# All engines' call orders, the iterations of some calls and the PSUM bank table of a four-layer kernel laid out anew

## The diff under test

The computation of every call is the same. What differs is where calls stand in the lists of TensorE, ScalarE, VectorE, GpSimd and SyncE, in which iteration some of them are made, which bank each tile uses, and that `b_k2_lo` (one 128 x 512 subtraction) runs on VectorE instead of GpSimd. On TensorE the last stretch of layer C's group moves by one iteration: `x1_T`, `c_v` and the second `c_attend` stand at the head of the next iteration, `ctx_T` stands in its group's own iteration, and `a_q` is made one iteration earlier. The diff of the bank table and of TensorE's list:

```diff
 BANK_ITEMS = {
-    "bank0": [["a_score1", 0], ["a_score5", 0], ["rough3", 1], ["hidden2", 2], ["c_score2", 1], ["c_o0", 1], ["c_v", 0]],
-    "bank1": [["c_o_T1", 2], ["q_T", 0], ["a_score2", 0], ["a_o", 0], ["rough4", 1], ["hidden4", 2], ["c_score5", 1]],
-    "bank2": [["v", 0], ["c_x_T", 1], ["hidden1", 2], ["a_o_T", 0], ["rough6", 1], ["c_score0", 1], ["hidden5", 2],
-        ["c_o_T0", 1]],
-    "bank3": [["c_y_T", 2], ["mix", 1], ["a_score3", 0], ["c_q", 1], ["rough5", 1], ["c_score3", 1], ["c_score6", 1],
-        ["ctx_T", -1]],
-    "bank4": [["k", 0], ["x3_T", 2], ["a_score7", 0], ["rough1", 1], ["max_T", 1], ["a_y_T", 0], ["c_score4", 1],
-        ["x1_T", 0], ["c_o1", 1]],
-    "bank5": [["key", 1], ["gate", 0], ["hidden0", 2], ["c_k", 0], ["c_score1", 1], ["a_out", 0], ["x_T", -1]],
-    "bank6": [["c_out", 2], ["k_T", 0], ["a_score6", 0], ["rough0", 1], ["rough7", 1], ["d_acc", 2]],
-    "bank7": [["q", 0], ["recept", 1], ["a_score0", 0], ["a_score4", 0], ["rough2", 1], ["hidden3", 2], ["c_score7", 1]],
+    "bank0": [["x1_T", 1], ["c_y_T", 2], ["recept", 1], ["a_score1", 0], ["a_score5", 0], ["rough0", 1], ["rough7", 1],
+        ["max_T", 1], ["hidden5", 2]],
+    "bank1": [["k", 0], ["gate", 0], ["hidden2", 2], ["c_score1", 1], ["c_o0", 1]],
+    "bank2": [["ctx_T", 0], ["mix", 1], ["a_score0", 0], ["a_score4", 0], ["rough3", 1], ["hidden3", 2], ["c_score2", 1],
+        ["a_y_T", 0], ["c_score6", 1]],
+    "bank3": [["c_o1", 2], ["hidden0", 2], ["a_score6", 0], ["d_acc", 2]],
+    "bank4": [["c_o_T1", 2], ["c_out", 2], ["a_score3", 0], ["c_x_T", 1], ["rough1", 1], ["rough6", 1], ["hidden4", 2],
+        ["c_score5", 1], ["c_o_T0", 1]],
+    "bank5": [["k_T", 0], ["a_score2", 0], ["a_o", 0], ["rough4", 1], ["x_T", -1], ["c_score4", 1], ["q", -1]],
+    "bank6": [["key", 1], ["v", 0], ["a_score7", 0], ["rough2", 1], ["rough5", 1], ["c_score0", 1], ["a_out", 0]],
+    "bank7": [["c_v", 1], ["q_T", 0], ["x3_T", 2], ["hidden1", 2], ["c_q", 1], ["a_o_T", 0], ["c_k", 0], ["c_score3", 1],
+        ["c_score7", 1]],
 }
...
@@ -870,44 +872,54 @@
                 u = group(k)
                 j = group(k - 1)
                 i = group(k - 2)
-                if u is not None:
-                    a_q(u)
+                if j is not None:
+                    x1_T(j)
+                if i is not None:
+                    c_attend(i, 1)
+                if j is not None:
+                    c_v(j)
+                if u is not None:
+                    ctx_T(u)
                 if i is not None:
                     c_o_T(i, 1)
                 if u is not None:
                     a_q_lo(u)
                 if j is not None:
+                    c_v_lo(j)
                     b_key(j)
                 if i is not None:
                     c_y_T(i)
-                if j is not None:
-                    b_key_lo(j)
                 if u is not None:
                     a_k(u)
                     a_k_lo(u)
+                if j is not None:
+                    b_key_lo(j)
                 if i is not None:
                     c_out(i)
                     c_out_lo(i)
-                if u is not None:
-                    a_q_T(u)
                 if j is not None:
                     b_recept(j)
                     b_recept_lo(j)
+                if u is not None:
+                    a_q_T(u)
+                    a_k_T(u)
+                if j is not None:
                     b_mix(j)
                     b_mix_lo(j)
                 if u is not None:
                     a_gate(u)
-                    a_k_T(u)
                     a_v(u)
+                if i is not None:
+                    x3_T(i)
+                if u is not None:
+                    a_scores(u, 0)
                     a_v_lo(u)
-                if i is not None:
-                    x3_T(i)
-                if u is not None:
                     a_gate_lo(u)
-                    a_scores(u, 0)
                 if i is not None:
                     d_hidden(i, 0)
                     d_hidden_lo(i, 0)
+                    d_hidden(i, 1)
+                    d_hidden_lo(i, 1)
                 if j is not None:
                     c_x_T(j)
                 if u is not None:
@@ -917,80 +929,68 @@
                     c_q(j)
                     c_q_lo(j)
                 if i is not None:
-                    d_hidden(i, 1)
-                    d_hidden_lo(i, 1)
-                if u is not None:
-                    a_attend(u, 1)
+                    d_hidden(i, 2)
                 if beginning(k, 1):
                     pe.wait_ge(sel_in, 16)
                     pe.wait_ge(dve_const, NDVE_CONST)
                 if j is not None:
                     c_rough(j, 0)
                 if u is not None:
-                    c_k(u)
-                    a_o_T(u)
-                if i is not None:
-                    d_hidden(i, 3)
-                if u is not None:
-                    c_k_lo(u)
-                if j is not None:
-                    c_rough(j, 1)
-                if i is not None:
-                    d_hidden(i, 2)
+                    a_attend(u, 1)
+                if i is not None:
                     d_hidden_lo(i, 2)
                     d_down(i, 0)
+                if u is not None:
+                    a_o_T(u)
+                if j is not None:
+                    c_rough(j, 1)
+                if i is not None:
                     d_down_lo(i, 0)
+                    d_hidden(i, 3)
                     d_down(i, 1)
+                if u is not None:
+                    c_k(u)
+                if i is not None:
                     d_hidden_lo(i, 3)
+                    d_down_lo(i, 1)
                     d_hidden(i, 4)
+                    d_hidden_lo(i, 4)
+                if u is not None:
+                    c_k_lo(u)
+                if i is not None:
+                    d_down(i, 2)
                 if j is not None:
                     c_max_T(j)
-                if i is not None:
-                    d_down_lo(i, 1)
+                if n is not None:
+                    x_T(n)
                 if j is not None:
                     c_scores(j, 0)
                     c_less_max(j, 0)
                 if i is not None:
-                    d_hidden_lo(i, 4)
-                    d_down(i, 2)
+                    d_hidden(i, 5)
+                    d_hidden_lo(i, 5)
                 if u is not None:
                     a_y_T(u)
                 if i is not None:
-                    d_hidden(i, 5)
                     d_down_lo(i, 2)
+                    d_down(i, 3)
+                    d_down_lo(i, 3)
                 if u is not None:
                     a_out(u)
                     a_out_lo(u)
-                if i is not None:
-                    d_hidden_lo(i, 5)
-                if j is not None:
-                    c_attend(j, 0)
+                if j is not None:
                     c_scores(j, 1)
                     c_less_max(j, 1)
-                if i is not None:
-                    d_down(i, 3)
-                    d_down_lo(i, 3)
+                    c_attend(j, 0)
+                if i is not None:
+                    d_down(i, 4)
+                    d_down_lo(i, 4)
+                    d_down(i, 5)
+                    d_down_lo(i, 5)
                 if n is not None:
-                    x_T(n)
-                if i is not None:
-                    d_down(i, 4)
+                    a_q(n)
                 if j is not None:
                     c_o_T(j, 0)
-                if i is not None:
-                    d_down_lo(i, 4)
-                if n is not None:
-                    ctx_T(n)
-                if i is not None:
-                    d_down(i, 5)
-                if u is not None:
-                    x1_T(u)
-                if i is not None:
-                    d_down_lo(i, 5)
-                if u is not None:
-                    c_v(u)
-                    c_v_lo(u)
-                if j is not None:
-                    c_attend(j, 1)
 
 
             pe.wait_ge(ident_in, 16)
```

Of the other engines, the lines that the text below speaks of (the rest are moves of the same kind):

```diff
 # VectorE
+            def b_k2_lo(u):
+                dve.wait_ge(*S["b_k2_hi"].after(u))
+                dve.tensor_tensor(flat(AB.y[:, 1]), AB.t1[:], raw(flat(AB.y[:, 0])), ALU.subtract).then_inc(S["b_k2_lo"].sem, 1)
...
 # GpSimd
-            def b_k2_lo(u):
-                pool.wait_ge(*S["b_k2_hi"].after(u))
-                pool.tensor_tensor(flat(AB.y[:, 1]), AB.t1[:], raw(flat(AB.y[:, 0])), ALU.subtract).then_inc(S["b_k2_lo"].sem, 1)
...
 # ScalarE
                 if j is not None:
+                    b_xs(j)
+                if i is not None:
+                    osb(i, "c_o1", CD.o_sb[1])
+                if j is not None:
+                    b_xk_hi(j)
```

More of the change, by code:

```diff
@@ L342, in body @@
                 n = group(k + 1)
+                u = group(k)
                 i = group(k - 2)
@@ L346, in body @@
                     load_ctx(n)
-                    mask(n)
```

(224 more changed lines are left out.)

4 lines of the change are left out of this document (1 added, 3 removed).

## The computation

```python
x = x + retention(layernorm(x), ctx, ctx)        # A: rotary q and k, decay mask, group norm, silu gate
x = x + channel_mix(layernorm(x))                # B: xk, xr from x and the token before; sigmoid(r) * (relu(k)**2 @ W_v)
x = x + cross_attention(layernorm(x), ctx, ctx)  # C: 16 heads, bias, mask, softmax
x = x + ffn(layernorm(x))                        # D: (silu(x @ wg.T) * (x @ wu.T)) @ wd.T, integer weights scaled by 1/127
```

## Baseline

| quantity | value |
|---|---|
| median of three runs | 1585.02 us (1582.53 to 1585.47) |
| profiled execution, its own time | 1586.83 us |
| its span on the core | 1584.9 us |
| TensorE matmuls busy | 1515.3 us (96%) |
| TensorE weight loads busy | 1408.6 us (89%) |
| VectorE busy | 1289.4 us (81%) |
| ScalarE busy | 946.1 us (60%) |
| GpSimd busy | 951.9 us (60%) |
| mean granted clock of TensorE | 0.978 |

### Its profile

The page is one execution under the profiler, slowest core; times in us unless marked ns, Lnnn a source line. Parts: engine busy times, 40 slices in busy tenths (PEclk is TensorE's granted clock), DMA queues, the critical chain, the costliest instruction groups (busy, mean ns, idle before and its releaser), DMA issues.

```text
span 1584.9 us, 51563 instructions
## 1 busy us (share of the span) xinstructions
PE 1515.3 (96%) x18178; PEld 1408.6 (89%) x18178; DVE 1289.4 (81%) x2745; ACT 946.1 (60%) x1811; POOL 951.9 (60%) x1642
## 2 busy tenths in 40 slices
PE   5689999999999999999999999999999999999986
PEld 4579999999999999999999999999999999999976
DVE  6668888888888888888888888888888888888852
ACT  4356665666656566666566665656666656666542
POOL 3545666666566666566666656666656666765642
PEclk8789999999999999999999999999999999999988
DMA  6000000000000000000000000000000000000000
GB/s 217 1 15 22 13 20 20 20 7 20 20 13 20 20 7 20 20 13 20 20 20 7 20 20 13 20 20 9 18 20 13 20 20 20 7 20 20 2 8 14
DMA packets 29500, 33.20 MB, mean 21 GB/s; under 512 B 2272, under 2 KB 27168, under 8 KB 29344
## 3 DMA queue, kind: packets, MB, share of 16 engines
q1 hardware_dynamic: 29472, 32.81, 6.3%
HBM read 24.42 MB, written 8.39 MB: 21 GB/s over the span
## 4 chain that ended last, share of the span: by engine, by line
PE 76%; POOL 9%; DVE 6%; ACT 4%; issue 3%; DMA 1%; POOLq 1%; SPq 1%; DVEq 0%; ACTq 0%
PE bank L428 18%; PE bank L412 13%; PE bank L435 9%; PE bank L445 8%; PE bank L419 5%; PE bank L791 4%; PE bank L590 4%; PE bank L855 3%; PE bank L459 3%; DVE ab_t L1425 2%; POOL gn_sq L1762 2%; PE bank L863 2%; PE bank L480 2%; POOL gn_var L1760 2%; POOL gn_rstd L1764 2%
## 5 line engine op out<-in xcount | busy, mean ns | idle before, releaser
L1771 POOL TENSOR_TENSOR h_lo<-cd_t,h_hi 128x256 fp32r<-128x256 f32 x192 | 152.9, 805 | 216.9 <-ACT h_hi L1162 216.9
L1147 ACT ACTIVATE cd_p<-bank,kcols 128x512 f32<-128x512 f32 x256 | 188.9, 779 | 19.7 <-PE bank L773 19.7
L1404 DVE TENSOR_TENSOR ab_p<-bank,decay 128x512 f32<-128x512 f32 x256 | 158.6, 681 | 20.7 <-PE bank L590 20.3
L1475 DVE TENSOR_REDUCE mx<-bank 128x4 f32<-128x512 f32 x256 | 158.9, 683 | 15.1 <-PE bank L731 12.2
L412 PE MATMUL bank<-cd_x_hi,d_gate_hi 128*128 128x256 f32 x384 | 112.6, 315 | 3.1 <-ACT cd_x_hi L1022 1.6
L1507 DVE SCALAR_TENSOR_TENSOR cd_t<-cd_t,bank 128x256 f32<-128x256 f32 x192 | 79.8, 416 | 39.8 <-ACT cd_t L1155 36.5
L1155 ACT ACTIVATE cd_t<-bank 128x256 f32<-128x256 f32 x192 | 72.9, 380 | 62.1 <-PE bank L419 62.0
L855 PE MATMUL bank<-d_down_hi,h_hi 128*128 128x256 f32 x384 | 108.2, 304 | 0.5 <-ACT h_hi L1162 0.5
L412 PE MATMUL bank<-cd_x_hi,d_up_lo 128*128 128x256 f32 x384 | 101.3, 285 | 0.0
L412 PE MATMUL bank<-cd_x_hi,d_up_hi 128*128 128x256 f32 x384 | 101.1, 283 | 0.0
L412 PE MATMUL bank<-cd_x_hi,d_gate_lo 128*128 128x256 f32 x384 | 100.8, 284 | 0.0
(11 more groups left out here) (273 smaller groups left out, 5609.6 us busy)
## 6 DMA issues: line engine op xcount, KB each, us to landing
xin<-in_x SPq DMA_DIRECT2D x32, 256.0 KB, 2.7
cin<-in_ctx SPq DMA_DIRECT2D x32, 256.0 KB, 2.9
out_x<-cd_xb SPq DMA_DIRECT2D x32, 256.0 KB, 2.2
decay<-in_decay SPq DMA_DIRECT2D x1, 1024.0 KB, 7.9
d_gate_landed<-in_d_gate SPq DMA_DIRECT2D x1, 768.0 KB, 6.9
d_up_landed<-in_d_up SPq DMA_DIRECT2D x1, 768.0 KB, 8.3
d_down_landed<-in_d_down SPq DMA_DIRECT2D x1, 768.0 KB, 9.7
bias<-in_bias SPq DMA_DIRECT2D x1, 512.0 KB, 8.9
```

Source lines behind the costliest of these rows:

```text
L1147: act.activation(flat(CD.p[:, g]), bank[:], ACT.Exp, bias=kcols[:, s, 1:2], scale=kcols[:, s, 0:1]).then_inc(r.drained(f"c_score{4 * s + g ...
L1404: dve.tensor_tensor(AB.p[:, g].rearrange("k c a q -> k c (a q)"), bank[:].rearrange("k (c n) -> k c n", c=NC), decay[:].rearrange("k (c h) ...
L1475: dve.tensor_reduce(mx[:].rearrange("q (c g) s a -> q g s c a", g=4)[:, g, s], bank[:].rearrange("q (c a k) -> q c a k", c=NC, a=2), AX_X, ...
L1771: pool.tensor_tensor(h_lo[:, i % 2, :], CD.t1[:, half_], raw(h_hi[:, i % 2, :]), ALU.subtract).then_inc(S["d_h_lo"].sem, 1)
```

## On the chip

The edit cost 1.2% of the run time.

The changed kernel took 1603.9 us (median of four runs, 1602.13 to 1605.52) beside 1584.94 us for the kernel before: a ratio of 1.0122 with a 95% interval of 1.0105 to 1.014, so it is slower by about 19 us. The profiled executions have spans of 1603.5 and 1584.9 us, 18.6 us apart.

The account below looks back on a forecast made before the run. The prediction took TensorE to bound the loop and summed 1585 - 9.3 (wait gone) - 4 (fewer transpose runs) + 5 (`c_rough(0)` wait) = 1577 us, range 1560 to 1595, with chances 0.58 faster, 0.15 within 0.2%, 0.27 slower.

Parts of the forecast that it names:

- the forecast's terms for the loop, 9.3 and 4 us off and 5 us on: In the loop: 9.3 us off for the `a_y_T` wait, 4 off for fewer transpose runs, 5 on for `c_rough(0)`.
- The loop is bound by TensorE: TensorE is busy 46.21 of 46.50 us in the loop, so a new order gives back only waits, hand-overs and ends.
- The wait of 0.29 us ahead of `a_y_T`: TensorE's one wait left in an iteration, before the transposes of `ab_t`, was taken as gone: 9.3 us off.
- Fewer runs of transposes, 4 us off: TensorE's transpose runs fall from 13 to 9; if 0.09 us each is hand-over, 11.5 us, a third counted.
- `c_rough(0)`, the first rough scores of layer C, waits 0.15 us: On TensorE, `c_rough(0)` follows `c_q` after only eight matmuls, so it waits for ScalarE's reads: 5 us on in all.
- `b_key` and `a_k_T` lose slack: On TensorE, `b_key` behind `x1_T` and `a_k_T` behind `a_k` get tighter; no size given in the main sum.
- The side remark: The forecast's sentence that `b_key` behind `x1_T` and `a_k_T` behind `a_k` lose slack too, without a size.
- the rival of 0.7 us an iteration: `b_key`, `a_k_T` and `c_rough(0)` together wait 22 us against 13 gained: 1594 us; chance of slower 0.27.
- VectorE can bear `b_k2_lo`: VectorE, busy only 39.50 of 46.50 us in the loop, can take over this operation; no cost counted.
- The ends stay as they are: The stretches outside the loop, the last 85 us holding 65.47 us of TensorE work, were left unchanged in the sum.

## Afterwards

### Why the prediction was wrong

The main cause of the measured loss is a collision that the forecast did not look for. The change moved GpSimd's `c_xb` (1.30 us) to the end of an iteration, where it starts when the store has landed, 0.08 us ahead of two VectorE operations of `b_shift`, layer B's shift by one token, that make xk. Those take 1.91 us instead of 0.88, `b_key` on TensorE, which needs xk, loses 0.29 us, and the loop takes 47.14 instead of 46.78 us an iteration: 29 x 0.36 = 10.4 of the 18.6 us by which the profiled spans differ. With that one call put back alone the two operations took 0.88 us again, the loop 46.79 us and the kernel 1595.86 us instead of 1603.9.

The other 8.2 us lie ahead of the third group, and their cause is open in the main. And once the collision is gone, the loop of 46.79 us is that of the kernel before: the forecast's terms for the loop, 9.3 and 4 us off and 5 us on, come to nothing in the sum.

Point by point:

- *The loop is bound by TensorE.* Right before and after: 46.2 us busy of 46.5 at the full granted clock. But the forecast took the shown idle time as the whole of what waits cost. A matmul is shown 0.28 us long while the next starts after 0.12 us, so `b_key`'s loss of 0.29 us shows no idle time at all. Only the distance from start to start has it.
- *The wait of 0.29 us ahead of `a_y_T`, the transposes of layer A's gated output, is gone, 9.3 us off.* This is the term that failed on the gain's side. Between 120 and 1480 us the shown wait fell from 8.4 to 5.3 us, by 3.1 us, because `a_y_T` still waits for VectorE's `a_yg` that makes its input (0.18 us shown in an iteration). From start to start the transposes began 0.57 us after the product ahead of them before and 0.46 us after the change: 0.11 us gained in an iteration.
- *Fewer runs of transposes, 4 us off.* The forecast took the 0.09 us by which the first product behind a run is late for a hand-over, that is, time that TensorE loses in going from transposes to products. It was not. In the changed kernel four transposes that follow four others take 0.43 us from start to start (729.42 - 728.99), and that is 0.36 us and the 0.08 to 0.09 us by which the first product behind a run was late. So what had been read as a hand-over is the transposes' own time, and merging runs saves nothing. That the changes of tile shape, 17 in either list, give nothing agrees with the loop of 46.79 us that is left once `c_xb` is put back.
- *`c_rough(0)`, the first rough scores of layer C, waits 0.15 us.* Mis-sized. It starts 0.27 us after the product ahead of it, where another change from 128 to 32 rows takes 0.21: about 0.06 us.
- *`b_key` and `a_k_T` lose slack.* The side remark named the right place, `b_key`, and put no price on it in the sum. In the rival of 0.7 us an iteration three places wait. `b_key` lost 0.29 us, and not for want of matmuls in front of it but for the collision; `c_rough(0)` lost 0.06; the transposes of `a_k_T` start 0.11 us apart and show none.
- *VectorE can bear `b_k2_lo`.* Right: with that operation back on GpSimd alone the loop stayed at 47.14 us and the kernel at 1604.33 us.
- *The ends stay as they are.* Wrong by 8.2 us, the other part of the loss. By the start of layer A's transposes `a_o_T` for the third group the changed kernel is 10.0 us behind (141.94 instead of 131.90 us), and the stretch behind the last such mark is 1.9 us shorter. In the first 120 us TensorE's shown waits add up to 48.0 us instead of 41.2. In the first iteration ScalarE's new list puts the rounding of weights that have not yet landed ahead of work that TensorE needs: 10.4 us of waiting for c_v, so that the first scores start at 31.0 instead of 23.0 us; 4.7 of the 10.0 us have been lost by the first group's mark. With c_v and b_r put back alone the scores moved to 24.1 us and the kernel stayed at 1603.98 us, since the next call behind a landing weight, the copy of the values, then held TensorE 6.79 us. With `c_xb`, those weights and the values put back together the kernel took 1591.78 us, and the third group's mark came 2.6 us earlier than with `c_xb` alone; but the intervals of the two overlap and their profiled spans are 1593.5 and 1593.3 us. So these calls delay the first iteration, and how much of that lasts to the end is not shown. About 6 us against the kernel before were left in any case. The other 5.3 of the 10.0 us are lost in the second and third iterations, where TensorE's shown waits are also longer (2.27 instead of 1.37 us ahead of layer C's transposes, for one); no run tried these.

What the forecast left out altogether is whether two engines would run side by side that had not before. The kernels had it: `c_xb` and the `b_shift` operations both read two tiles in the SBUF, and the change moved the one to where a store's landing, not the list, starts it.

### What to carry to other kernels

When a new order is laid out from durations, look for pairs of VectorE and GpSimd operations that read the SBUF and come to run side by side: a duration measured alone need not hold there, and an operation that a DMA's landing starts can meet any neighbour. On an engine that looks busy all the time, measure from start to start: a wait shorter than an instruction's shown length costs its full time and shows no idle. And an order tuned for the loop needs a second look in the first iterations, where a call that waits for a landing weight holds up everything listed behind it on its engine, and where putting back one such call only uncovers the next.

### What the runs showed of the hardware that was not expected

- A VectorE operation with two SBUF inputs took up to 1.549 us behind a GpSimd addition that had started 0.08 us before it and kept its own time of 1.30 us. With that addition put back to its old place none of these operations took more than 0.485 us. The operations of `b_shift` for xk, two in an iteration, in the changed kernel (shortest, median and longest, in ns):

```profile
L1437 DVE SCALAR_TENSOR_TENSOR ab_qk<-ab_t,cols,xs x64: 472/482/1549, 66.9 to 1531.2; 128x256 f32<-128x256 f32 x64
```

  The Trainium skill, page "SBUF — State Buffer", section "Who interferes with whom", says that a VectorE instruction with two SBUF inputs contends with a GpSimd instruction that reads SBUF, since its second input comes through a read interface that the two share, and that the shared ports are an exclusive lock. This trace agrees: the operation was up to 1.07 us longer beside an addition of 1.30 us.
- It goes the other way too. In the first iteration, while VectorE prepared the low parts of the d weights (1.75 us each, two SBUF inputs), GpSimd's small layer norm instructions took longer. GpSimd's timeline of the changed kernel there:

```profile
40.82 0.42 POOL L1714 TENSOR_SCALAR a_negmean<-a_mv 128x2 f32<-128x2 f32 x1 [6.53 <-DVE a_mv L1325]
41.33 1.59 POOL L1715 TENSOR_SCALAR a_vareps<-a_mv 128x2 f32<-128x2 f32 x1
42.99 2.10 POOL L1717 TENSOR_TENSOR a_rstd<-a_vareps,half 128x2 f32<-128x2 f32 x1
45.31 2.97 POOL L1721 TENSOR_SCALAR xh<-xin,a_negmean,a_rstd 128x256 f32<-128x256 f32 x2 [0.22 <-POOL a_rstd L1717]
```

  The second and third take 0.19 and 0.70 us in the loop, for two elements a partition; the last two together take 1.10 us there. In the kernel before, where the same four come at 49.61 us, behind the d weights, they took 0.19, 0.19, 0.70 and 1.18 us.
- VectorE operations that read one operand from PSUM kept their time beside GpSimd: 0.68 us at 732.74 us, with a GpSimd subtraction of 1.31 us running from 732.29 us, and no more than 0.692 us in any of the 64 operations of that form.
